# Picking the session weights on chip, and running the last two matmul layers in pairs of steps

### Which function is being tuned?

```python
# B, C, T = 64, 64, 1024; HID = 128; 8 sessions
K = 2.0 * jnp.einsum('hn,hnl->hl', Ct, jnp.exp(P)).real        # (64, 1024), from log_dt, C, A
y = jnp.fft.irfft(rfft(u, n=2*L) * rfft(K, n=2*L)[None])[..., :L]
x = x + (y + u * D[:, None]) * (arange(L) < length[:, None])[:, None, :]
...
xm = x * cmask[:, :, None]
W, b = W_sess[session_ids], b_sess[session_ids]                # (B, 64, 128), (B, 128)
h = jax.nn.gelu(jnp.einsum('bct,bch->bht', xm, W) + b[:, :, None], approximate=False)
out = jnp.einsum('bht,hs->bst', h, W2) + b2[None, :, None]
x = x + out * tmask[:, None, :]
```

### What does the change do?

All 8 session matrices are loaded once into `ws`, on both halves of the partitions (two transfers of 256 KB). In place of SP's 64 loads, POOL reads each item's id into a register and multiplies the picked matrix by the mask into `wb`, one multiply of 64x128 for each item, after every second of its adds. `hid` has four buffers and lies in the upper half of `wf`. TensorE's order in the second stage becomes hidden, hidden, outputs, outputs.

```diff
@@ -126,10 +126,11 @@
         yst = sb("yst", [P, 2, 2, DUOS, P])
 
         xc = sb("xc", [P, PG, T])
-        hid = sb("hid", [P, 2, 2, HALF])
+        hid = wf[:, 4:8].rearrange("p k (b t) -> p k b t", b=2)
         tmask = sb("tmask", [P, 2, HALF], F16)
         z = sb("z", [P, ZRING, T])
         wb = sb("wb", [P, PAIRS, HID])
+        ws = sb("ws", [P, SESS, HID])
 
         row_i = xc[:, PG - 1, :].bitcast(I32)
 
@@ -191,7 +192,7 @@
         y_last = sem("y_last")
         y_stored = [sem(f"y_stored{n}") for n in range(2)]
         xc_loaded = [sem(f"xc_loaded{n}") for n in range(PG)]
-        wb_loaded = sem("wb_loaded")
+        in_ws = sem("in_ws")
         wb_masked = sem("wb_masked")
         row_done = sem("row_done")
         mm1_done = sem("mm1_done")
@@ -276,13 +277,6 @@
             def store_y(i, k):
                 for h in range(2):
                     store_channel(i, k, h)
-
-            def load_weights(i, k):
-
-                for b in range(2):
-                    s = sp.value_load(sids[0:1, bass.ds(i * GROUP + (2 * k + b), 1)], min_val=0, max_val=SESS - 1)
-                    sp.dma_start(wb[b * C:(b + 1) * C, bass.ds(i * PG + k, 1), :].rearrange("c q n -> c (q n)"),
-                                 w_sess[bass.ds(s, 1)].rearrange("s c n -> (s c) n")).then_inc(wb_loaded, 16)
 
             def load_first_x(k):
                 for h in range(2):
@@ -312,6 +306,8 @@
             sp.dma_start(sids[:], sid.rearrange("(a b) -> a b", a=1)).then_inc(in_sids, 16)
             sp.dma_start(bs[:], b_sess).then_inc(in_late, 16)
             sp.dma_start(w2_s[:], w2).then_inc(in_late, 16)
+            for b in range(2):
+                sp.dma_start(ws[b * C:(b + 1) * C], w_sess.rearrange("s c n -> c s n")).then_inc(in_ws, 16)
             sp.dma_start(b2_col[:], bass.AP(b2.tensor, 0, [[0, 2], [1, C], [1, 1]])).then_inc(in_late, 16)
 
             def body1(i):
@@ -322,11 +318,6 @@
                         store_y(i - (k == 0), (k - 1) % PG)
                     if k % 2 == 1 and makes(i):
                         store_kernels(i * 2 + (k // 2 + AHEAD))
-                    if isinstance(i, int) and i == 0 and k == 0:
-                        sp.wait_ge(in_sids, 16)
-                    elif k == 0:
-                        sp.wait_ge(wb_loaded, i * (GROUP * 16))
-                    load_weights(i, k)
                     if isinstance(i, int) and i == BODIES - 1 and k == 1:
                         sp.wait_ge(tables_done, 1)
                         for n in range(2):
@@ -401,17 +392,21 @@
             pool.wait_ge(krow_done, 1)
             decay_arguments(nc.gpsimd, slice(GROUP, 2 * GROUP), mag_arg[1])
 
-            def mask_weights(i):
-                own = bass.ds(i * PG, PG)
-                pool.wait_ge(wb_loaded, i * (GROUP * 16) + GROUP * 16)
-                nc.gpsimd.tensor_tensor(wb[:, own, :], wb[:, own, :],
-                                        cols[:, own, 2:3].to_broadcast([P, PG, HID]), ALU.mult
-                                        ).then_inc(wb_masked, 1)
+            def pick_weights(i, k):
+                pair = bass.ds(i * PG + k, 1)
+                for b in range(2):
+                    own = slice(b * C, (b + 1) * C)
+                    own_sid = pool.value_load(sids[0:1, bass.ds(i * GROUP + (2 * k + b), 1)], min_val=0, max_val=SESS - 1)
+                    nc.gpsimd.tensor_tensor(wb[own, pair, :], ws[own, bass.ds(own_sid, 1), :],
+                                            cols[own, pair, 2:3].to_broadcast([C, 1, HID]), ALU.mult
+                                            ).then_inc(wb_masked, 1)
+                    pool.wait_ge(wb_masked, i * GROUP + (2 * k + b + 1))
 
             def body1(i):
                 if not (isinstance(i, int) and i == 0):
                     pool.wait_ge(tables_done, 1)
-                    mask_weights(i - 1)
+                    pool.wait_ge(in_sids, 16)
+                    pool.wait_ge(in_ws, 32)
                 for k in range(GROUP):
                     if isinstance(i, int) and i == BODIES - 1 and k == GROUP - 1:
                         break
@@ -421,9 +416,15 @@
                                             ).then_inc(x_added, 1)
                     if k == 0 and decays_left(i):
                         decay_arguments(nc.gpsimd, bass.ds(i * GROUP + 2 * GROUP, GROUP), mag_arg[1])
+                    if k % 2 == 1 and not (isinstance(i, int) and i == 0):
+                        pool.wait_ge(x_added, i * GROUP + (k + 1))
+                        if isinstance(i, int) and i == BODIES - 1:
+                            for n in range(3 * (k // 2), min(3 * (k // 2) + 3, 2 * PG)):
+                                pick_weights(i - 1 + n // PG, n % PG)
+                        else:
+                            pick_weights(i - 1, k // 2)
 
             bodies_of(pool, body1)
-            mask_weights(BODIES - 1)
 
 
             for k in range(STEPS - 1):
@@ -521,9 +522,9 @@
 
             for k in range(STEPS):
                 act.wait_ge(mm1_done, k + 1)
-                need(act, mm2_done, k - 1)
+                need(act, mm2_done, k - 3)
                 for b in range(2):
-                    nc.scalar.activation(hid[:, k % 2, b, :], ps_h[:, k % 2, b, :], ACT.Gelu,
+                    nc.scalar.activation(hid[:, k % 4, b, :], ps_h[:, k % 2, b, :], ACT.Gelu,
                                          bias=cols[:, k // 2, b:b + 1]).then_inc(hid_done, 1)
 
 
@@ -848,13 +849,13 @@
 
 
             pe.wait_ge(y_done, C)
-            pe.wait_ge(wb_masked, BODIES - 1)
+            pe.wait_ge(wb_masked, (BODIES - 1) * GROUP)
 
             def hidden(k):
                 q, half = k // 2, slice((k % 2) * HALF, (k % 2 + 1) * HALF)
                 need(pe, hid_done, 2 * (k - 2) + 2)
                 if k % 2 == 0 and q == PAIRS - PG:
-                    pe.wait_ge(wb_masked, BODIES)
+                    pe.wait_ge(wb_masked, B)
                 if k == 0:
                     pe.wait_ge(early_rows, 32)
                     pe.wait_ge(late_rows, 32)
@@ -870,16 +871,18 @@
                 pe.wait_ge(hid_done, 2 * k + 2)
                 need(pe, z_done, k - 1)
                 for b in range(2):
-                    last = nc.tensor.matmul(ps_o[b * C:(b + 1) * C, k % 2, :], w2_s[:], hid[:, k % 2, b, :],
+                    last = nc.tensor.matmul(ps_o[b * C:(b + 1) * C, k % 2, :], w2_s[:], hid[:, k % 4, b, :],
                                             start=True, stop=True)
                 last.then_inc(mm2_done, 1)
 
             for k in range(2):
                 hidden(k)
-            for k in range(STEPS):
-                outputs(k)
-                if k + 2 < STEPS:
-                    hidden(k + 2)
+            for q in range(PAIRS):
+                if q + 1 < PAIRS:
+                    for k in range(2 * q + 2, 2 * q + 4):
+                        hidden(k)
+                for k in range(2 * q, 2 * q + 2):
+                    outputs(k)
 
 
 _INS = ["x", "itok_B_78_3631", "itok_B_0_7", "itok_B_2182_4065", "_lenS", "L0_cond_log_dt", "L0_cond_C",
```

### Where does the old version spend its time?

How to read it: one execution, slowest core, us unless ns; L and a number is a source line. 1 busy time by engine, 2 the same in 40 slices (tenths; PEclk the granted TensorE clock), 3 DMA queues, 4 the chain that set the end, 5 groups by cost and what they waited for, 6 DMA issues and landing times.

```text
span 443.2 us, 7766 instructions
## 1 busy us (share of the span) xinstructions
PE 409.1 (92%) x2268; PEld 250.4 (57%) x2268; DVE 323.4 (73%) x541; ACT 242.5 (55%) x321; POOL 185.7 (42%) x160
## 2 busy tenths in 40 slices
PE   2199999999998999999999999988999999999995
PEld 1068788787776777867866887862222222222221
DVE  6859987787877967958959865451767777777775
ACT  4573853664654745636636544332665665665663
POOL 3203445225324334235224325240665665666654
PEclk9999999999999999999999999999999999999999
DMA  2389789999998899898988979965489889999883
GB/s 70 77 225 305 194 247 278 259 261 227 269 253 231 243 270 244 238 255 261 262 218 265 279 232 268 255 154 159 149 244 271 234 256 269 244 248 270 244 274 143
DMA packets 96380, 103.56 MB, mean 234 GB/s; under 512 B 10078, under 2 KB 79846, under 8 KB 96358
## 3 DMA queue, kind: packets, MB, share of 16 engines
q1 hardware_dynamic: 64214, 87.37, 69.5%
q10 hardware_dynamic: 32144, 15.92, 13.3%
HBM read 69.41 MB, written 33.85 MB: 233 GB/s over the span
## 4 chain that ended last, share of the span: by engine, by line
PE 31%; SPq 30%; DMA 21%; DVE 8%; issue 7%; ACT 2%; ACTq 0%; POOL 0%; DVEq 0%
SPq L213 19%; DMA kr<-krow 16%; PE ps_y L865 15%; PE ps_t L873 14%; SPq L284 4%; SPq L283 3%; DMA wf<-kr 3%; SPq L264 3%; DVE wl L684 1%; PE ps_y L813 1%; DVE yst L689 1%; DMA xc<-xcd 1%; DMA xcd<-yst 1%; ACT wh L485 1%; DMA ld<-in_L_cond_log_dt 1%
## 5 line engine op out<-in xcount | busy, mean ns | idle before, releaser
L420 POOL TENSOR_TENSOR yst<-yst,xin 128x512 f32<-128x512 f32 x63 | 82.3, 1323 | 154.1 <-DVE yst L689 154.1
L813 PE MATMUL ps_y<-wh,xh 128*128 128x384 f32 (+2 forms) x320 | 114.2, 357 | 4.7 <-DVE wl L684 4.0
L526 ACT ACTIVATE hid<-ps_y,cols 128x512 f32<-128x512 f32 x128 | 80.9, 685 | 65.0 <-PE ps_y L865 65.0
L432 POOL TENSOR_TENSOR z<-z,xc 128x512 f32<-128x512 f32 x63 | 80.0, 1270 | 61.3 <-DVE z L751 61.3
L684 DVE TENSOR_TENSOR wl<-wf,wh 128x896 fp32r<-128x896 f32 x64 | 70.4, 1103 | 46.5 <-ACT wh L485 46.4
L813 PE MATMUL ps_y<-wh,xl 128*128 128x384 f32 (+2 forms) x320 | 104.2, 326 | 0.0
L813 PE MATMUL ps_y<-wl,xh 128*128 128x384 f32 (+2 forms) x320 | 103.9, 325 | 0.0
L485 ACT CAST wh<-wf 128x896 fp32r<-128x896 f32 x64 | 58.5, 940 | 64.3 <-DMA wf<-kr 64.3
L813 PEld LDWEIGHTS ps_y<-wh,xh 128*128 128x128 f32 x320 | 60.1, 188 | 37.2 <-issue 28.9
L751 DVE SCALAR_TENSOR_TENSOR z<-ps_t,b_col,tmask 128x512 f32<-128x512 f32 x64 | 48.0, 750 | 42.8 <-PE ps_t L873 42.8
L865 PE MATMUL ps_y<-xc,wb 64*128 64x512 f32 x256 | 72.0, 640 | 1.5 <-DMA xc<-xcd 1.5
(11 more groups left out here) (123 smaller groups left out, 326.5 us busy)
## 6 DMA issues: line engine op xcount, KB each, us to landing
wf<-kr SPq DMA_DIRECT2D x31, 1024.0 KB, 7.1
xcd<-yst SPq DMA_DIRECT2D x127, 128.0 KB, 6.2
out<-z SPq DMA_DIRECT2D x31, 512.0 KB, 5.3
xc<-xcd SPq DMA_DIRECT2D x30, 512.0 KB, 4.4
xin<-in_x ACTq DMA_DIRECT2D x116, 128.0 KB, 6.4
wb<-in_L_cond_W_sess SPq DMA_DIRECT2D x64, 32.0 KB, 3.3
xin<-in_x SPq DMA_DIRECT2D x12, 128.0 KB, 3.2
wf<-kr SPq DMA_DIRECT2D x2, 512.0 KB, 4.9
```

Of the source, the lines that this page charges most:

```text
L420: nc.gpsimd.tensor_tensor(own, own, xin[:, k // 2, k % 2], ALU.add).then_inc(x_added, 1)
L432: nc.gpsimd.tensor_tensor(z[:, m % ZRING, half], z[:, m % ZRING, half], xc[:, m % PG, half], ALU.add).then_inc(out_done, 1)
L526: nc.scalar.activation(hid[:, k % 2, b, :], ps_h[:, k % 2, b, :], ACT.Gelu, bias=cols[:, k // 2, b:b + 1]).then_inc(hid_done, 1)
L813: last = nc.tensor.matmul(dst, v[:, xs, h, cols], lags(w, (2 * k + h) % 4, c, duos), start=(c == 0 and t == 0), stop=False)
```

### How long did it take before?

| | |
|---|---|
| time, median of 3 | 443.94 us (442.81 to 447.25) |
| the profiled execution | 445.15 us, span 443.2 us |
| granted TensorE clock | 1.00 in every stretch |
| 20 to 160 us (first stage) | PE busy 136.49 of 140.00, DMA share 0.90, 250 GB/s |
| 160 to 300 us (first stage) | PE busy 132.75 of 140.00, DMA share 0.88, 245 GB/s |
| 320 to 380 us (second stage) | PE 60.00 of 60.00, DVE 43.56, ACT 36.74, POOL 36.84, DMA share 0.87, 254 GB/s |
| weight loads of 32 KB on SP | 64, about 0.57 us of issue each |
| step of the second stage | outputs matmuls start at 308.31 and, one step later, at 310.38 us |

### What happened to the run time?

New time over old: 0.9724, so faster.

The changed kernel takes 432.65 us (median of 4, 431.5 to 433.25) against 444.99 us, a ratio of 0.9724 (95% interval 0.9691 to 0.9756).

| | before | after | difference |
|---|---|---|---|
| last convolution matmul ends, 16 filler matmuls start | 297.31 | 285.87 | -11.4 |
| from there to the first matmul of the second stage | 8.52 | 15.45 | +6.9 |
| from there to the end of the span | 137.4 | 130.0 | -7.4 |
| TensorE's wait for xc in the gap | 1.5 | 8.4 | |
| DMA packets | 96380 | 92317 | |

The account below looks back on a forecast made before the run. The prediction took TensorE to set the second stage's pace and to be 97% busy in the first apart from its waits: 443.9 - 8.5 (second stage) - 2 (first stage) + 0.5 (transition) = 434 us, 429 to 439.5 us in 8 of 10 cases.

Parts of the forecast that it names:

- The first stage: First stage: without the weight loads (64 issues, 2.1 MB), TensorE's waits for kernels and split weights shrink; 2 us less.
- the sum's three terms: Whole kernel: second stage 8.5 us less, first stage 2 us less, transition between them 0.5 us more.
- The paired order: Second stage: two change-overs in two steps instead of four take 4.14 us to about 3.79 us, 31 times, 11 us less.
- the price of a change-over: Second stage, TensorE: switching between hidden and outputs matmuls costs 0.20 us (hidden) or 0.15 us (outputs).
- What would be given back to the DMA engines: Second stage: busier DMA engines and earlier-needed xc tiles hold the pair at 3.87 us, not 3.79, leaving 8.5 us gain.
- its floor: Second stage: the path of mask step, POOL's add and xc landing, about 8.2 us, holds a pair to at least 3.65 us.
- 97% busy otherwise: First stage: TensorE waited only 8.5 us for DVE's kernels and 4.0 us for split weights, and is 97% busy otherwise.
- The border of the stages: Transition to the second stage: POOL's picks ahead of the last adds and the later first output may lose 0.5 us.
- POOL as idle for half of the stage: First stage: POOL is idle over half of it and has room for 64 short multiplies.

### Why the prediction held, and which of its terms did not

The main cause of the measured gain is twofold. The first stage ended 11.4 us earlier because SP no longer read ids and issued 64 loads, and the second stage ran 9.3 to 9.8 us shorter because TensorE changed kinds of matmul half as often. Against that, 8.6 to 8.8 us were lost at the border of the stages: 6.7 to 6.9 us of waiting behind POOL's picks, and 1.9 us at the lower clock. The 11.4 us is from one pair of traces: in three traces of the old first stage it ended at 295.6 to 297.3 us, in four of the new one at 285.5 to 286.0, so the gain is 9.6 to 11.9 us.

The predicted 434 us (429 to 439.5) holds the measured 432.65 us, but of the sum's three terms only the second stage's (8.5 us forecast, 7.4 measured) had about the right size. The first stage gave 9.4 us more than forecast, and the gap between the stages took 6.4 us more. That these two nearly cancelled was luck.

- **The paired order: right.** The forecast took the price of a change-over from two measured times (8 hidden matmuls in a row 1.99 us, 4 alone 1.13 us) and gave 3.79 us for a pair of steps. The trace has 3.79 us. With the order alone changed, the kernel took 435.4 us and its second stage 127.6 us instead of 137.4, which is 9.8 us of the 10.9 that the price gives; with the four buffers alone it took 444.1 us, unchanged. The Trainium skill, TensorEngine Tiling (Array Packing), Key Properties, says that a change of tiling mode drains TensorE. By that rule, two like phases in a row should be cheaper; the traces agree, with 0.20 us (hidden) and 0.15 us (outputs) for each change-over.
- **What would be given back to the DMA engines: too large.** The forecast raised the pair from 3.79 to 3.87 us for late input tiles, 2.5 us over the stage. The landing time stayed at 4.4 us although the DMA share rose from 0.87 to 0.94, and late tiles cost 0.6 us in all. The path itself was read rightly: a tile is late once it lands about half a microsecond slower than the median, as the one did that took 5.04 us and held TensorE up by 0.36 us. (The durations that the forecast names for it add up to 7.9 us and not 8.2, so its floor is about 3.5 us for a pair and not 3.65; neither was reached.) The 1.9 us of needless caution happen to equal what the clock took at the stage's start (1.9 us), which the forecast did not have.
- **The first stage: mis-sized, 2 us forecast, 11.4 us measured.** The step that failed was "97% busy otherwise", read as TensorE setting the pace (it was 97.5% busy from 20 to 160 us and 94.8% from 160 to 300). The page before had the contrary in its chain: 30% SP and 21% transfers against 31% TensorE, nearly all of which is the second stage's (29%). From 90 to 250 us that chain held no TensorE at all; after the change it held nothing else. SP needed 17.2 us for each four channels, 5.1 of them waiting for its own store of taps; after, the same takes 16.0 us, TensorE's pace. With 64 loads of only 16 bytes put back on SP, the convolution ended at 303.7 us instead of 285.9 and the kernel took 451.4 us; with 2.1 MB of reads put back in 8 transfers, at 96541 packets against 92317, it took 431.9 us, unchanged. So it was SP's instructions, not the bytes. Busy TensorE time hid it: from 27.3 to 286 us it rose only from 251.1 to 256.9 us, 2.3%, while the weight loads' time rose from 201.6 to 209.6 us, 4.0%, and the stage from 27.3 us on became 4.2% shorter (270.0 to 258.6 us). The Trainium skill, Perfetto Trace Analysis, Identifying the Most-Contended Engine, warns that matmul busy time does not tell how close TensorE is to its limit, and names in its place the arithmetic done as a share of the peak and the weight-load busy time; this pair of traces agrees on the latter, by those two growth rates.
- **The border of the stages: mis-sized, 0.5 us forecast, 6.9 us measured in the gap.** The forecast counted POOL as idle for half of the stage and looked at averages. But in the last body POOL makes 16 picks, 10 of them between its last four adds (6, two adds, 4, the last add), and each takes 1.13 to 1.32 us from one to the next, of which the multiply is 0.40 us; the rest is the read of the id and the wait for its own result. The last store, the load of xc and the second stage queue up behind them. With only those last picks moved behind the last add, the kernel took 425.2 us (0.9595 of the time before), the gap was 8.75 us instead of 15.45, and the first 8 matmuls took 1.99 us instead of 3.80.
- **The clock: not foreseen.** TensorE had run at the full level (2.4 GHz) until it stood idle for 8.3 us; the granted clock was then 0.62 in the idle stretch and 0.61 in the 5.1 us behind it, and 1.00 again after. The second stage lasted 130.0 us with it and 128.1 without; this 1.9 us is why the stage's net gain was 7.4 us. The Trainium skill, TensorE: Matmul & The Clock Gate, What's actually happening, describes a clock that falls to half when the engine has been idle; the trace agrees by these rows.

### What carries over to other kernels?

Ask the chain of waits who sets the pace of a stage before believing a busy share of 97%: an engine that only issues transfers does not appear among the busy ones, and 64 reads and issues on it were worth 10 to 12 us here, and no more only because TensorE became the limit next. When matmuls of two shapes that tile TensorE differently alternate, group them, and measure the price from a place in the trace where two of a kind already stand together. Work moved to an idle engine must be looked at in the last body, where the engine's next ordinary task is what the following stage waits for.

### What did the runs show of the hardware?

- A change between matmuls that split the rows and matmuls that split the columns cost 0.15 to 0.20 us, each way, with no idle time in TensorE's records.
- On SP, reading one id from SBUF into a register took 0.30 us as a median before, and 0.63 us in the run with small loads; POOL's reading of the same ids is not the reason, since SP's reads took 0.47 us and more from 31.6 us on and POOL's first came at 73.8 us.
- Issuing a transfer of 32 KB took SP 0.56 to 0.58 us as a median, in a loop's bodies and in written-out ones alike. Issuing one of 16 bytes took 0.27 to 0.33 us in the written-out bodies and 0.74 us as a median in the loop's. What makes both slower stays open.
- At a DMA share of 0.94 to 0.95, transfers of 512 KB still landed in 4.4 us as a median, as at 0.87.
- After 8.3 us without a matmul TensorE ran at the lower clock for most of the next 5.1 us: 8 matmuls took 3.80 us instead of 1.99.
